# Fewer idle products in F1's opening, four score banks for slots 4 and 5, and slot 7's turn behind slot 6's

**Profiler page.** The page is one execution under the profiler, slowest core; times in us unless marked ns, Lnnn a source line. Parts: engine busy times, 40 slices in busy tenths (PEclk is TensorE's granted clock), DMA queues, the critical chain, the costliest instruction groups (busy, mean ns, idle before and its releaser), DMA issues.

```text
span 218.3 us, 3082 instructions; the slowest of 8 cores (213.3 to 218.3 us)
## 1 busy us (share of the span) xinstructions
PE 189.7 (87%) x953; PEld 136.1 (62%) x953; DVE 131.6 (60%) x352; ACT 128.3 (59%) x280; POOL 131.0 (60%) x148
## 2 busy tenths in 40 slices
PE   0589889989998978989888699699979999999982
PEld 0458648668785447555554575477557788888851
DVE  2358428667566877777856636546197656656551
ACT  3049357999867276889967648440046645454541
POOL 0479783699599963298573849633004955656551
PEclk9999999999999996999999789889999999999997
DMA  6899999600000000000000000000000000000001
GB/s 118 197 247 314 333 301 335 239 3 3 2 0 0 0 0 5 0 2 0 3 0 0 0 0 5 0 0 3 0 0 0 0 5 0 0 0 0 3 2 50
DMA packets 4995, 11.83 MB, mean 54 GB/s; under 512 B 497, under 2 KB 2290, under 8 KB 4850
## 3 DMA queue, kind: packets, MB, share of 16 engines
q1 hardware_dynamic: 4258, 10.07, 15.5%
q0 software_dynamic: 144, 1.18, 1.6%
q10 hardware_dynamic: 576, 0.38, 1.1%
HBM read 11.36 MB, written 0.26 MB: 53 GB/s over the span
## 4 chain that ended last, share of the span: by engine, by line
PE 53%; ACT 16%; DVE 14%; POOL 7%; issue 6%; DMA 2%; POOLq 1%; ACTq 0%; DVEq 0%
PE bank L736 16%; PE bank L747 9%; ACT sc L1180 5%; PE bank L605 5%; POOL h_lo L503 4%; DVE sc L1560 4%; PE bank L910 3%; DMA first<-in_first 2%; PE bank L893 2%; PE bank L875 2%; ACT sq L1142 2%; PE bank L812 2%; ACT act_t L1081 2%; PE bank L926 2%; PE bank L867 2%
## 5 line engine op out<-in xcount | busy, mean ns | idle before, releaser
L503 POOL TENSOR_TENSOR h_lo<-h,h_hi 128x512 fp32r<-128x512 f32 (+1 forms) x40 | 51.2, 1294 | 36.0 <-ACT h_hi L1090 35.2
L480 POOL TENSOR_TENSOR w_lo<-w_raw,w_hi 128x384 fp32r<-128x384 f32 (+1 forms) x40 | 39.8, 1016 | 10.1 <-DVE g L1439 3.7
L1453 DVE TENSOR_TENSOR h<-act_t,bank 128x512 f32<-128x512 f32 (+1 forms) x38 | 26.0, 687 | 23.6 <-ACT act_t L1081 23.5
L1081 ACT ACTIVATE act_t<-bank 128x512 f32<-128x512 f32 (+1 forms) x40 | 23.7, 599 | 25.3 <-PE bank L736 25.3
L511 POOL TENSOR_TENSOR sc<-sc,small 128x320 f32<-128x320 f32 x32 | 22.9, 738 | 17.8 <-DVE small L1571 17.3
L736 PE MATMUL bank<-xs_hi,w_hi 128*128 128x512 f32 (+1 forms) x74 | 29.5, 398 | 1.6 <-ACT act_t L1081 1.4
L736 PE MATMUL bank<-xs_hi,w_lo 128*128 128x512 f32 (+1 forms) x74 | 29.1, 393 | 0.0
L736 PE MATMUL bank<-xs_lo,w_hi 128*128 128x512 f32 (+1 forms) x74 | 29.0, 394 | 0.0
L1464 DVE TENSOR_TENSOR h<-h,bank 128x512 f32<-128x512 f32 (+1 forms) x38 | 25.6, 687 | 3.5 <-DVE h L1453 0.5
L1090 ACT CAST h_hi<-h 128x512 fp32r<-128x512 f32 (+1 forms) x40 | 24.2, 614 | 4.6 <-DVE h L1453 2.2
L1180 ACT ACTIVATE sc<-sc,small,rqb 128x320 f32<-128x320 f32 x32 | 20.7, 648 | 7.0 <-DVE small L1564 6.8
(11 more groups left out here) (225 smaller groups left out, 339.2 us busy)
## 6 DMA issues: line engine op xcount, KB each, us to landing
w_raw<-in_w SPq DMA_DIRECT2D x7, 576.0 KB, 19.9
w_raw<-in_w SPq DMA_DIRECT2D x8, 384.0 KB, 9.0
sel<-in_sel POOLq DMA_DIRECT2D x1, 1152.0 KB, 12.2
wa_raw<-in_wa SPq DMA_DIRECT2D x2, 384.0 KB, 12.3
w_raw<-in_w SPq DMA_DIRECT2D x1, 573.0 KB, 24.3
x_res<-in_x SPq DMA_DIRECT2D x2, 128.0 KB, 6.1
wA<-in_wA SPq DMA_DIRECT2D x1, 256.0 KB, 4.3
wo<-in_wo SPq DMA_DIRECT2D x1, 256.0 KB, 10.3
```

Of the source, the lines that this page charges most:

```text
L480: return pool.tensor_tensor(lo[:, at:at + width], raw[:, at:at + width], hi[:, at:at + width].bitcast(F32), ALU.subtract)
L503: pool.tensor_tensor(h_lo[0:w, u % HS_BUFS, :], h32[0:w, u % H_BUFS, :], h_hi[0:w, u % HS_BUFS, :].bitcast(F32), ALU.subtract).then_inc(S. ...
L1081: act.activation(act_t[0:w, u % 2, :], a_bank(u)[0:w, :], ACT.Silu).then_inc(S.silu, 1)
L1453: ins_ = dve.tensor_tensor(h, a, b, ALU.mult)
```

**Starting point.**

| what | value |
|---|---|
| median of 3 runs | 220.98 us (220.01 to 221.3) |
| profiled execution, its own time | 220.12 us |
| its span on the slowest core | 218.3 us |
| TensorE, VectorE, ScalarE, GpSimd busy | 87%, 60%, 59%, 60% |
| chain that ended last, TensorE's share | 53% (idle products, L605: 5%) |
| granted clock, 116 to 128 us | 0.86 |
| granted clock, 128 to 140 us | 1.00 |
| granted clock, 140 to 147.5 us | 0.77 |
| granted clock, 147.5 to 209 us | 1.00 |

**Task.**

```python
x = x + tanh(g_xattn[0]) * L0_xattn(layernorm(x), ctx, ...)
x = x + tanh(g_ffn[0]) * L0_ffn(layernorm(x), ...)            # 4 experts, "F0"
x = x + tanh(g_xattn[1]) * L1_xattn(ctx, layernorm(x), mask)  # "pass C"
x = x + tanh(g_ffn[1]) * L1_ffn(layernorm(x), ...)            # shared + 8 experts, "F1"

# L1_xattn, per batch: 256 latents (rows of x), 64 context rows, 8 heads of 64
q, k, v = latents @ Wq, kv_input @ Wk, kv_input @ Wv          # 320 keys
q, k = l2norm(q) * q_scale, l2norm(k) * k_scale
attn = softmax(where(mask, q @ k.T * 8, max_neg))
out = layer_norm((attn @ v) @ Wo) * ln_o_w + ln_o_b
```

**Modification.** In F1's opening one idle product of 512 columns stands where six did. The second pairs of score blocks of slots 4 and 5 go to banks 5 and 6, and the orders of TensorE, ScalarE and VectorE around them follow. Slot 7's first two key tiles are turned right behind slot 6's, into banks 0 and 1, and copied by ScalarE right behind slot 6's copies; the third tile stays in slot 7's turn. One group of batch 1's output projection moves behind slot 7's values.

```diff
@@ -433,7 +433,13 @@
         PT_BANKS = (2, 3, 7)
         N_BANKS, L_BANKS = (7, 3), (1, 3)
 
-        SCORE_BANKS = {(m, t): {(0, 1): (2, 7), (1, 0): (4, 3)}.get((m, t), (0, 1)) for m in range(SLOTS) for t in range(2)}
+        SCORE_BANKS = {(m, t): {(0, 1): (2, 7), (1, 0): (4, 3), (4, 1): (5, 6), (5, 1): (5, 6)}.get((m, t), (0, 1)) for m in range(SLOTS) for t in range(2)}
+
+        LAST_PT_BANKS = (0, 1, 7)
+
+        def pt_bank(m, kt):
+
+            return bank[(LAST_PT_BANKS if m == SLOTS - 1 else PT_BANKS)[kt]]
 
         MIDDLE_BY_ACT = SLOTS - 2
 
@@ -772,7 +778,7 @@
                     for u in range(EARLY_UPS):
                         for second in (False, True):
                             up_half(u, 0, 2, second)
-                    keep_clock_up(6, to=G_BANKS[0])
+                    keep_clock_up(1, to=G_BANKS[0])
                     pe.wait_ge(S.rows, 2)
                     turn_half(S, 1)
                     keep_clock_up(1, parts=2, to=G_BANKS[0])
@@ -849,6 +855,7 @@
                 _, b, c = w
                 if w[0] == "o":
                     pe.wait_ge(c_o, 4 * b + 4)
+                    pe.wait_ge(c_sm, 24)
                     mm = c_out(b, (0, 1, 2, 3))
                     mm.then_inc(c_y, 1)
                     return
@@ -886,8 +893,10 @@
                         pe.wait_ge(c_lat, 1)
                     if (m, t) == (1, 1):
                         pe.wait_ge(c_sm, 2)
+                elif (m, t) == (4, 1):
+                    pe.wait_ge(c_tk, len(TK))
                 else:
-                    pe.wait_ge(c_sm, 4 * m + 2 * t)
+                    pe.wait_ge(c_sm, {(5, 0): 18, (5, 1): 20, (6, 0): 22}.get((m, t), 4 * m + 2 * t))
                 for half in range(2):
                     part = slice(64 * half, 64 * half + 64)
                     pe.matmul(bank[SCORE_BANKS[m, t][half]][:, 0:KEYS], qcT[part, b, g, t * P:(t + 1) * P], kcT[part, b, g, :],
@@ -898,7 +907,7 @@
                 b = m // 4
                 if kt == 0:
                     pe.wait_ge(c_pn, 2 * m + 2)
-                if m > 0:
+                if m > 0 and (m < SLOTS - 1 or kt == 2):
                     pe.wait_ge((c_p0, c_p1, c_p2)[kt], m)
                 elif kt == 1:
                     pe.wait_ge(c_sm, 6)
@@ -907,7 +916,7 @@
                 for it in range(4):
                     t, half = divmod(it, 2)
                     to = half * NT + t * P
-                    mm = pe.transpose(bank[PT_BANKS[kt]][0:r, to:to + P], sc[:, m % 3, it, at:at + r], eye[:, :])
+                    mm = pe.transpose(pt_bank(m, kt)[0:r, to:to + P], sc[:, m % 3, it, at:at + r], eye[:, :])
                 mm.then_inc(c_pt, 1)
 
             def c_values(m):
@@ -968,26 +977,31 @@
                         c_work(w)
                     if m + AHEAD < SLOTS and m not in (2, 3):
                         c_scores(m + AHEAD, 0)
-                    for kt in range(3):
+                    for kt in range(3) if m < SLOTS - 1 else (2,):
                         c_turn_p(m, kt)
+                    if m == SLOTS - 2:
+                        c_turn_p(m + 1, 0)
+                        c_turn_p(m + 1, 1)
                     for w in second:
                         if w not in EARLY:
                             c_work(w)
                     if m == 3:
-                        c_scores(4, 1)
+                        c_scores(5, 0)
                     elif m + AHEAD < SLOTS and m != 2:
                         c_scores(m + AHEAD, 1)
                     if m == SLOTS - 1:
-                        pe.wait_ge(c_o, SLOTS - 1)
+                        pe.wait_ge(c_o, SLOTS - 2)
                         pe.wait_ge(c_yd, 1)
-                        c_out(1, (0, 1, 2))
+                        c_out(1, (0, 1))
                     c_values(m)
+                    if m == SLOTS - 1:
+                        c_out(1, (2,))
                     for w in third:
                         c_work(w)
                     if m == 2:
                         c_scores(4, 0)
+                        c_scores(4, 1)
                     if m == 3:
-                        c_scores(5, 0)
                         c_scores(5, 1)
                 S = S_OF[L1.name]
                 pe.wait_ge(S.rows, 1)
@@ -1181,19 +1195,21 @@
                                           accum_out=small[:, 2, it:it + 1])
                 ins_.then_inc(c_exp, 1)
 
-            def c_p_in(m):
+            def c_p_in(m, parts=(0, 1, 2)):
 
                 b = m // 4
                 if m >= 2:
                     act.wait_ge(c_pv, m - 1)
-                act.wait_ge(c_pt, 3 * m + 1)
-                act.copy(pcT[:, m % 2, 0, :], bank[PT_BANKS[0]][:, :]).then_inc(c_p0, 1)
-                if m >= MIDDLE_BY_ACT:
+                if 0 in parts:
+                    act.wait_ge(c_pt, 3 * m + 1)
+                    act.copy(pcT[:, m % 2, 0, :], pt_bank(m, 0)[:, :]).then_inc(c_p0, 1)
+                if 1 in parts and m >= MIDDLE_BY_ACT:
                     act.wait_ge(c_pt, 3 * m + 2)
-                    act.copy(pcT[:, m % 2, 1, :], bank[PT_BANKS[1]][:, :]).then_inc(c_p1, 1)
-                act.wait_ge(c_pt, 3 * m + 3)
-                part = slice(NCTX * b, NCTX * (b + 1))
-                act.copy(pcT[part, m % 2, 2, :], bank[PT_BANKS[2]][part, :]).then_inc(c_p2, 1)
+                    act.copy(pcT[:, m % 2, 1, :], pt_bank(m, 1)[:, :]).then_inc(c_p1, 1)
+                if 2 in parts:
+                    act.wait_ge(c_pt, 3 * m + 3)
+                    part = slice(NCTX * b, NCTX * (b + 1))
+                    act.copy(pcT[part, m % 2, 2, :], pt_bank(m, 2)[part, :]).then_inc(c_p2, 1)
 
             def c_o_in(m):
                 b, g = divmod(m, 4)
@@ -1228,9 +1244,12 @@
                     first, second, third = beside(m)
                     for w in first:
                         c_work(w)
-                    c_p_in(m)
                     if m == 3:
                         c_exps(4, 0)
+                    c_p_in(m, (0, 1, 2) if m < SLOTS - 1 else (2,))
+                    if m == SLOTS - 2:
+                        c_p_in(m + 1, (0, 1))
+                    if m == 3:
                         c_exps(4, 1)
                     elif m + AHEAD < SLOTS and m != 2:
                         c_exps(m + AHEAD, 0)
@@ -1575,7 +1594,7 @@
                 if m >= 2:
                     dve.wait_ge(c_pv, m - 1)
                 dve.wait_ge(c_pt, 3 * m + 2)
-                dve.tensor_copy(pcT[:, m % 2, 1, :], bank[PT_BANKS[1]][:, :]).then_inc(c_p1, 1)
+                dve.tensor_copy(pcT[:, m % 2, 1, :], pt_bank(m, 1)[:, :]).then_inc(c_p1, 1)
 
 
             def c_y_stats(b):
@@ -1632,14 +1651,14 @@
                 for m in range(SLOTS):
                     first, second, third = beside(m)
                     if m == 3:
+                        c_masked(4, 1)
                         c_p_in(m)
-                        c_masked(4, 1)
                         c_reciprocals(4, 0)
+                        c_masked(5, 0)
                         c_reciprocals(4, 1)
-                        for t in range(2):
-                            c_masked(5, t)
-                        for t in range(2):
-                            c_reciprocals(5, t)
+                        c_masked(5, 1)
+                        c_reciprocals(5, 0)
+                        c_reciprocals(5, 1)
                         continue
                     if m + AHEAD < SLOTS:
                         c_masked(m + AHEAD, 0)
```

**Effect.** The edit saved 3.9% of the run time.

| kernel | median | ratio to the kernel before | 95% interval |
|---|---|---|---|
| before | 220.57 us (4 runs) | 1 | |
| changed | 211.71 us (4 runs, 211.15 to 212.37) | 0.9611 | 0.9576 to 0.9646 |

A forecast was written before the change was run, and what follows sets the result against it. The end was taken as set by a path through F1's opening, with TensorE on idle products, and the attention slots, where four engines hand scores round. 3.5 + 1.5 + 1 = 6.0 us of 221.0 gives 215.0 us, range 212.3 to 218.4.

The forecast's parts named there:

- One idle product instead of six saves 3.5 us: F1's opening: TensorE turns batch 1's rows at about 152.85 instead of 156.35; 3.5 us go, all on the path.
- Four banks for slots 4 and 5 save 1.5 us of schedule: Slots 4 and 5: slot 4's turn can start at 121.1 instead of 123.4; of that 2.3 us, 1.5 us counted.
- Slot 7's turn behind slot 6's saves 1 us: Slots 6 and 7: two thirds of slot 7's turn can start some 2 us sooner; only about 1 us saved.
- The clock is a risk, by up to 10 us: F1's first 20 us or so: a clock fall returns some 10 us, about 225 us; slower by over 0.5%: chance 0.04.
- the three schedule terms: F1's opening 3.5 us, slots 4 and 5 1.5 us, slots 6 and 7 1 us: 6.0 us claimed saved.
- still has to be done: Slots 6 and 7: the same TensorE work must precede slot 7's values, so only about 1 us is saved.
- short falls of the clock: F1 after the change: short falls cost 1 to 2 us only, as the 2.82 us turn against 1.53 us elsewhere.
- The upper end of the range: Whole kernel: 218.4 us, if only the 3.5 us saving in F1's opening came, less an us.
- the first term: F1's opening: 3.5 us saved by one idle product ahead of the turn of batch 1's rows.

**Why the prediction was partly right, and what it left out.**

The main cause of the 8.9 us is in three parts. First, five idle products fewer in F1's opening: the turn of batch 1's rows now follows their writing by 0.66 us instead of 4.0, 3.4 us on every core. Second, the slots' order: from slot 4's first scores to batch 1's rows takes 33.2 us instead of 35.2, 2.0 us on every core. Third, about 3.3 us that stretches of TensorE at half clock in the slots cost the slowest cores before, and no core after. The third is shown by a kernel that moves nothing and only puts one idle product into each of three gaps of TensorE: 216.58 us against 219.84, with 35.20 to 35.22 us from slot 4's first scores to batch 1's rows on all eight cores, the time that before only the four cores had whose clock stayed whole. The parts add up to 8.7 us.

Point by point:

- *One idle product instead of six saves 3.5 us.* Right. From the start of the rows to their turn 3.4 us go on every core; with this edit alone the kernel took 217.24 us against 219.84 (ratio 0.9854, or 3.2 us), and with the six put back into the changed kernel 214.29 us, ratio 0.9741 against 0.9611, or 2.9 us.
- *Four banks for slots 4 and 5 save 1.5 us of schedule.* Right for the schedule: 1.5 us on the cores whose clock stayed whole (33.69 against 35.20 us). But alone they brought the time to 215.57 us, ratio 0.9787, or 4.7 us, as they also close the gaps of 1.39 and 1.17 us after which the clock fell to half.
- *Slot 7's turn behind slot 6's saves 1 us.* Too large: 0.47 us on the one core whose clock stayed whole, with this part alone 218.68 us against 219.84. The turn did start 1.9 us sooner there, as forecast, but TensorE exchanged one wait for another: it waits 1.34 us for GpSimd's division of slot 7, where it had waited 1.70 for the copies of slot 6, and slot 7's values start only 0.6 us sooner. In the whole change it does a second service: with the four banks and without it, three cores of eight still fell to half clock behind the gap of 1.70 us and lost 1.6 us each; with it, none did.
- *The clock is a risk, by up to 10 us, as the idle products hold it up in F1.* This did not come: with one instead of six every core has 1.00 through F1's opening, in the changed kernel and in the one with this edit alone.

The forecast was 215.0 us, at the least 212.3, and 211.71 was measured. The step that failed is the sum itself: it had the three schedule terms (6.0 us forecast, 5.4 measured) and no term for clock given back, which came to about 3.3 us. The evidence was in the rows of the kernel before. The turn of slot 7 at 2.82 us against 1.53 elsewhere, on the slowest core, was counted as TensorE work that "still has to be done", and short falls of the clock were priced at 1 to 2 us by that very turn, but only on the side of the losses. The same prices belonged on the side of the gains, as the change closes the very gaps behind which the clock fell: with 1 to 2 us for each of the slowest core's two falls in the slots, the sum would have been 8 to 10 us, around the 8.9 measured. Nor was the slowest core's timeline laid beside a neighbour's, which would have shown 38.42 us against 35.20 from slot 4's first scores to batch 1's rows. The upper end of the range, the first term less an us, comes to 218.5 and not 218.4 us, which changes nothing.

The Trainium skill, page "TensorE: Matmul & The Clock Gate", section "A second HAM failure mode: psum-queue depth-cycling", describes a kernel in which TensorE, going round its PSUM banks, idles briefly between groups of products so often that its clock swings between half and full. By that section, the trace of the kernel before agrees: scores waiting for a bank left 1.39 and 1.17 us, and 0.50 of the clock followed on core 1. The Trainium skill's page "Perfetto Trace Analysis", section "Optimization Strategy", says that a gap that comes back again and again on an engine can mean too little PSUM for the next tile; two more banks closed both gaps here, so it bears that out too.

**What to carry to other kernels.**

Compare the cores of one trace between the same two instructions: here the schedule gave every core the same time (35.20 to 35.22 us), what a core had on top was clock, and the slowest of eight cores sets the time. Count a gap of TensorE twice, once for its length where it is on the path and once for the half clock that can follow, whether the gap is on the path or not; an idle product inside a wait costs nothing (3.3 us faster here), while one that runs past the wait costs the part that runs past it (3.4 us of the 4.4 us of five products). When forecasting, look for what the slowest core already loses to the clock, and ask if the change gives it back.

**What the runs showed of the hardware.**

- Three kernels that have the same gaps of 1.39 and 1.17 us in slots 4 and 5 (the kernel before, the one with one idle product, and the one with slot 7's turn moved) fell to half clock on four, eight and seven cores of eight. A short fall cost 1.6 us (35.27 against 33.69 us on two cores of the kernel with four score banks alone), a longer one, with 0.50 from 122 to 128 us, 2.8 us (37.97 against 35.20 us), and two falls up to 4.2 us in all (39.44 us in the kernel with one idle product, against 35.20).
- Gaps of 1.39 and 1.17 us with 0.8 us of scores between them were enough for it, and so was one of 1.70 us; on core 6 of the kernel before, the fall came as the first of them ended. Where the 1.70 us stood, a fall came behind it on 7 of 24 cores in three kernels. With 0.33 us left of the first, nothing of the second and 0.84 of the third, no core of eight fell in slots 4 to 7, in two kernels. With 0.97 us ahead of slot 3's values and 1.34 us ahead of slot 7's turn, none of the changed kernel's did either.
- The wait of 0.77 us in F1's opening, behind one idle product, left the clock at 1.00 on all cores, and so did the later one of 1.36 us in the same kernel. Why a fall came on one core and not on its neighbour with the same timeline stays open; no run here tells.
